# Rows by one-hot product or by gather: a fifteenth picked table and dot products of one sample per 32-column tile in a recommendation tower

## The chip, the cores and the metric

The program runs on one NeuronCore of one Trainium2 chip. The metric is the device time of one execution in microseconds (us); most executions of one kernel agree within some tenths of a per cent to a per cent. The engines are PE (TensorE: matmuls; PEld are its weight loads), DVE (VectorE), ACT (ScalarE), POOL (GpSimd) and SP (SyncE, which here only issues DMAs).

## The reference, cut to what matters

For 512 samples, one row of 128 numbers is taken from each of 32 tables (1000 to 125000 rows each), all pairs of the 32 rows are multiplied, and three dense layers follow.

```python
e = jnp.stack([tbl_0[ids[:, 0]], tbl_1[ids[:, 1]], ...], axis=1)   # (512, 32, 128)
dot = jnp.einsum('bnd,bmd->bnm', e, e)
z = dot[:, iu, ju]                                # the 496 pairs with i < j
h = jnp.concatenate([z, dense_ctx], axis=1)       # (512, 512)
h = jnp.maximum(h @ W_top1 + b_top1, 0.0)         # (512, 512)
h = jnp.maximum(h @ W_top2 + b_top2, 0.0)         # (512, 256)
y = h @ W_top3                                    # (512, 1)
```

## The kernel before, in words

All in f32, with `emb` [128, 512 samples, 32 features] in SBUF as the place where the rows meet, the 128 numbers of a row along the partitions. Rows get there on two ways.

**Picked tables** (`PICK` = 14, the smallest: eleven of 1000 rows in 8 chunks of 128, three of 1250 rows in 10 chunks). The whole table is loaded (`table_load`, L230 to L235 on SP), split into a high part (`split_high`, ACT, `copy` at L417) and a low part (`split_low`, DVE, L309). For each chunk a one-hot matrix [128 rows of the table, 512 samples] is made, and PE multiplies high and low with it (`pick`, L557 and L559). `BY_ACT[t]` of a table's one-hot chunks are made in two steps, compared on DVE into f16 (`make_narrow`, L336, one instruction a chunk) and copied to f32r by ACT (L438, one instruction for all); the others are made by DVE directly (L326, up to three chunks an instruction). The products land in `two_ps`, two tables to a pair of banks, and ACT copies them to `emb`: two tables at once (`pick_out`), and the last two one by one (`pick_alone`).

**Gathered tables** (the other 18). POOL gathers 128 rows an indirect DMA (L300), 72 in all: for each block of 128 samples one tile of two gathers (tables 17 and 18, one table each, `lone0`, `lone1`, `MORE` = 2) and four tiles of four gathers (32 samples x 16 tables). PE turns a tile round by transposes (`turn`, L567; the last tile in two halves, L579) and ACT copies it to `emb` (`emb_out`). There are 20 tiles (`NB`); four are held at once, so a tile's gathers wait for the turn of the tile four before. Tiles 0 to 12 are turned between the picked tables, tile 13 (`TURNED`) right before the dot products, the others after dot group 3, after group 5 and so on.

**Dot products.** The 512 samples are 8 groups of 64, two groups a block. A matmul takes two samples at once: stationary and moving are the same [128, 64], the output is 64 x 64, of which the two 32 x 32 squares on the diagonal are used; `tile_position` alternates between the two 64-column halves of the array (`dot_pairs`, L599). In the trace each such f32 matmul stands as two weight loads and two matmul instructions, so a group is 64 matmul instructions. ACT copies the first half of a group out of PSUM and DVE the second (`copy_dots`, L191). The squares are stored to DRAM (`dots_store`, L195) and read back skewed (`pairs_load`, L201) so that the pairs of a block lie along partitions. For blocks 0, 1 and 3 SP and ACT issue half of the stores and loads each, for block 2 SP all of them. Both issue in program order and wait in between (`block_out`, `block_in` on SP; `half_out`, `half_in` on ACT), ACT with its copies between them.

ACT's order in the middle is written out by hand:

```python
dots_out(0); dots_out(1); half_out(0); emb_out(TURNED); dots_out(2); dots_out(3); half_in(0)
for k in range(TURNED + 1, NB - 5): emb_out(k)
half_out(1); dots_out(4); dots_out(5); emb_out(NB - 5); emb_out(NB - 4); half_in(1); dots_out(6)
```

and PE's is: groups 0 to 3, turns of tiles 14 up to `NB - 6`, groups 4 and 5, turns of tiles 15 and 16, the first half of group 6, layer 1 of blocks 0 and 1 (`sum1`, L618), tiles 17 and 18, the rest of the dots with the last tile in two halves and layer 1 of block 2 in between, layer 2 of blocks 0 to 2 (L629), layer 1 of block 3, and the rest of layers 2 and 3 (L634).

Of the kernel before, what the change touches and what calls it, by code (L numbers as in the profile page):

```python
# [5 lines left out]
B, F, D = 512, 32, 128  # L6
# [3 lines left out]

PICK = 14
PICKED = sorted(range(F), key=lambda f: (ROWS[f], f))[:PICK]
GATHERED = [f for f in range(F) if f not in PICKED]
# [21 lines left out]

BY_ACT = [2, 4, 5, 5, 5, 5, 5, 5, 5, 5, 5, 6, 6, 6]

ALONE, AHEAD = 2, 2

TWOS = -(-PICK // 2)  # L40
# [5 lines left out]
GRP, BLK = 64, 128  # L46
# [3 lines left out]
TB, SUB = 4, 32  # L50
# [20 lines left out]

def build(nc, row_ids, pick_ids, tables, lone0, lone1, picked, context, w1, w2, small, y):
    f32, f32r, i32, i16 = mybir.dt.float32, mybir.dt.float32r, mybir.dt.int32, mybir.dt.int16
# [3 lines left out]
    with ctx:  # L77
# [8 lines left out]

        lone = [lone0, lone1]
        ident = sb("ident", [P, P], f32)
# [16 lines left out]

        dot_sb = home
        pairs = sb("pairs", [P, BLOCKS, 4, PC, BLK // 4], f32)
# [80 lines left out]
        def copy_dots(copy, grp, j):  # L188

            at = GRP // 4 * (grp % 2) + GRP // 8 * j  # L190
            return copy(dot_sb[:, grp // 2 % 2, :, at:at + GRP // 8],  # L191
                        dot_ps[grp % 2][j][:, :].rearrange("p (g c) -> p c g", c=2 * F))

        def dots_store(queue, r, s):
            queue.dma_start(dot_out[r][s, 0:F * F, :].rearrange("(a j) g -> a j g", j=F),  # L195
                            dot_sb[32 * s:32 * s + 32, r % 2, F * (s % 2):F * (s % 2) + F, :]
                            ).then_inc(dots_stored[r], 16)
# [18 lines left out]
        def copy_last_dots(copy, half):  # L216

            at = BLK // 4 - GRP // 8 + GRP // 16 * half
            return copy(dot_sb[:, LAST % 2, :, at:at + GRP // 16],
                        last_dot_ps[half][:, 0:B // 2].rearrange("p (g c) -> p c g", c=2 * F))  # L220

# [62 lines left out]
        def _(pool):  # L284
# [7 lines left out]
            for k in range(NB):  # L292
# [4 lines left out]
                for i in range(TILES[k]):  # L297
                    c = TILE0[k] + i
                    one_table = k % BANKS == 0
                    pool.indirect_dma_start(  # L300
                        rows[:, k % ROWS_HELD, i, :], None, lone[i] if one_table else tables,
                        bass.IndirectOffsetOnAxis(ap=id_sb[:, 0, c:c + 1] if one_table else row_no[:, c:c + 1], axis=0)
# [112 lines left out]
        def _(act):  # L415
# [63 lines left out]
            for t in range(PICK):  # L479
                if t + 2 < PICK:  # L480
                    make_onehots(t + 2)
                if t >= PICK - 2:
                    pick_alone(t)
                elif t % 2:
                    pick_out(t // 2)
# [57 lines left out]
        def _(pe):  # L543
# [39 lines left out]
            def dot(grp, j):  # L583
# [3 lines left out]
                if grp >= 2:  # L587
                    if j == 0:
                        pe.wait_ge(dots_act, grp - 1)
                    else:  # L590
                        pe.wait_ge(dots_dve, grp - 1)
                dot_pairs(dot_ps[grp % 2][j], GRP * grp + GRP // 2 * j, GRP // 4)

            def dot_pairs(bank, b0, n):
                for i in range(n):
                    g, h = divmod(i, 2)
                    e = emb[:, b0 + 2 * i:b0 + 2 * i + 2, :].rearrange("p b f -> p (b f)")
                    out = bank[64 * h:64 * h + 64, 64 * g:64 * g + 64]
                    last = pe.matmul(out, e, e, start=True, stop=True, tile_position=(0, 64 * h))  # L599
                last.then_inc(dots, 1)  # L600

            def last_dot(half):
# [4 lines left out]
                else:  # L607
                    pe.wait_ge(emb_ready, NB)
                    pe.wait_ge(dots_dve, GROUPS - 2)
                dot_pairs(last_dot_ps[half], B - SUB + SUB // 2 * half, GRP // 8)  # L610

# [96 lines left out]
def layout(inputs):  # L708
# [25 lines left out]
    for a in range(F - 1):  # L734
# [12 lines left out]
        "tables": np.concatenate([tbl[f] for f in GATHERED[:4 * TB]]),  # L747
        "lone0": tbl[GATHERED[4 * TB]],
        "lone1": tbl[GATHERED[4 * TB + 1]],
        "picked": np.concatenate([np.pad(tbl[f], ((0, P * k - ROWS[f]), (0, 0))) for f, k in zip(PICKED, KR)]),  # L750
# [17 lines left out]
```

## Time and profile before

| what | us |
|---|---|
| median of 3 runs (lowest, highest) | 122.01 (120.56, 122.34) |
| the profiled execution's own time | 121.89 |
| its span, first to last instruction | 120.1 |

The profile is of one execution. Times in its rows are us from the span's start. A group row gives busy time and the mean of one in ns; a timeline row start, length, engine, line, operation, out<-in and how many instructions of a kind were merged. An engine's matmuls are pipelined, so the length of a merged row reaches to the end of its last instruction, and the pace is the distance from start to start. A name ending in q is the sequencer of an engine, which issues DMAs.

### The profile page before, as it was taken

How to read it: one execution, taken by the hardware profiler on the slowest of the kernel's cores; microseconds unless marked ns; L12 is line 12 of the kernel's file. 1: busy time of each engine (PE TensorE's matmuls, PEld its weight loads, DVE VectorE, ACT ScalarE, POOL GpSimd, SP SyncE). 2: the span in 40 equal slices, each digit the busy share in tenths (PEclk: the TensorE clock that was granted, in tenths of full speed). 3: DMA queues.
4: the chain of work that ended last, by engine and by line, in shares of the span. 5: the costliest groups of instructions: out<-in, count | busy, mean ns of one | idle time of the engine just before them, and what ended most of it. 6: DMA issues, size and time to landing. Idle time of an engine off the chain costs nothing.

```text
span 120.1 us, 2592 instructions
## 1 busy us (share of the span) xinstructions
PE 107.9 (90%) x1008; PEld 89.3 (74%) x1008; DVE 77.3 (64%) x162; ACT 71.7 (60%) x75; POOL 72.0 (60%) x80
## 2 busy tenths in 40 slices
PE   0395799999999999999999999999679999999993
PEld 0372588888778678767676888999579989989971
DVE  1999999999999999999999700442201251134112
ACT  4259999999999899899976515150721032100231
POOL 2767777777777777777777777777777700000000
PEclk9999999999999999999999999999999999999999
DMA  3997767567568558659894112183748430243000
GB/s 94 227 328 245 231 254 213 152 228 241 117 231 265 158 158 288 173 215 271 185 382 141 44 51 63 45 231 96 229 142 244 124 95 0 44 143 81 0 0 1
DMA packets 10991, 19.29 MB, mean 161 GB/s; under 512 B 2386, under 2 KB 7378, under 8 KB 10979
## 3 DMA queue, kind: packets, MB, share of 16 engines
q1 hardware_dynamic: 7234, 12.96, 34.1%
q0 software_dynamic: 2304, 4.72, 15.1%
q10 hardware_dynamic: 1440, 1.44, 3.5%
q8 instruction: 8, 0.13, 0.4%
q14 instruction: 5, 0.03, 0.1%
HBM read 17.02 MB, written 2.13 MB: 159 GB/s over the span
## 4 chain that ended last, share of the span: by engine, by line
PE 43%; ACT 8%; DVE 6%; issue 6%; DMA 4%; ACTq 2%
PE two_ps L618 10%; PE two_ps L557 7%; PE two_ps L559 6%; ACT emb L417 5%; PE free_ps L599 4%; PE two_ps L599 4%; DMA dot_out<-home 4%; PE free_ps L629 4%; PE two_ps L629 2%; DVE low L309 2%; PE turn_ps L567 2%; DVE narrow L336 2%; ACT high L417 2%; PE two_ps L634 2%; ACTq L201 2%
## 5 line engine op out<-in xcount | busy, mean ns | idle before, releaser
L300 POOL DMA_INDIRECT rows<-tables,row_no x64 | 63.3, 988 | 19.5 <-issue 19.2
L557 PE MATMUL two_ps<-onehot,high 128*128 128x512 f32 x118 | 49.3, 418 | 8.0 <-DVE low L309 7.7
L559 PE MATMUL two_ps<-onehot,low 128*128 128x512 f32 x118 | 47.0, 398 | 0.0
L557 PEld LDWEIGHTS two_ps<-onehot,high 128*128 128x128 f32 x118 | 22.6, 192 | 17.0 <-DVE low L309 7.4
L438 ACT ACTIVATE onehot<-narrow 128x2560 fp32r<-128x2560 f16 (+3 forms) x15 | 32.5, 2172 | 1.4 <-DVE narrow L336 1.4
L559 PEld LDWEIGHTS two_ps<-onehot,low 128*128 128x128 f32 x118 | 22.8, 193 | 4.1
L326 DVE TENSOR_TENSOR onehot<-pick_id,free_ps 128x1536 fp32r<-128x1536 int16 (+2 forms) x16 | 23.0, 1441 | 0.0
L336 DVE TENSOR_SCALAR narrow<-pick_id,own_row 128x512 f16<-128x512 int16 x69 | 21.6, 376 | 0.0
L309 DVE TENSOR_TENSOR low<-home,high 128x512 fp32r<-128x512 f32 (+1 forms) x33 | 20.7, 632 | 0.0
L417 ACT ACTIVATE high<-home 128x1024 fp32r<-128x1024 f32 (+2 forms) x17 | 16.2, 953 | 3.7 <-DMA home<-picked 3.6
L417 ACT ACTIVATE emb<-turn_ps 128x512 f32<-128x512 f32 (+1 forms) x20 | 10.9, 552 | 12.6 <-PE turn_ps L567 6.2
L340 DVE TENSOR_SCALAR h<-two_ps,small_sb 128x128 f32<-128x128 f32 x15 | 4.3, 345 | 13.4 <-PE two_ps L618 12.5
L618 PE MATMUL two_ps<-pairs,w_sb 128*128 128x128 f32 x104 | 12.8, 278 | 0.0
L618 PEld LDWEIGHTS two_ps<-pairs,w_sb 128*128 128x128 f32 x104 | 12.1, 192 | 0.2
L417 ACT ACTIVATE emb<-two_ps 128x1024 f32<-128x1024 f32 (+1 forms) x8 | 8.9, 1110 | 5.2 <-PE two_ps L559 5.2
L300 POOL DMA_INDIRECT rows<-lone,id_sb x8 | 7.9, 989 | 4.0 <-issue 1.8
L599 PE MATMUL free_ps<-emb 128*64 128x64 f32 x272 | 9.2, 224 | 1.2 <-ACT emb L417 1.2
L567 PE MATMUL turn_ps<-ident,rows 128*128 128x128 f32 x68 | 10.1, 274 | 0.0
L599 PEld LDWEIGHTS free_ps<-emb 128*64 128x64 f32 x272 | 8.4, 138 | 2.2 <-ACT emb L417 1.9
L191 DVE COPY home<-free_ps 128x512 f32<-128x512 f32 x4 | 2.8, 691 | 10.8 <-PE free_ps L599 10.8
L567 PEld LDWEIGHTS turn_ps<-ident,rows 128*128 128x128 f32 x68 | 8.2, 140 | 1.8
L599 PE MATMUL two_ps<-emb 128*64 128x64 f32 x240 | 8.1, 223 | 1.0 <-ACT emb L417 1.0
(37 smaller groups left out, 53.3 us busy)
## 6 DMA issues: line engine op xcount, KB each, us to landing
home<-picked SPq DMA_DIRECT2D x10, 512.0 KB, 4.1
home<-picked SPq DMA_DIRECT2D x3, 640.0 KB, 4.6
pick_id<-pick_ids SPq DMA_DIRECT2D x12, 128.0 KB, 4.1
w_sb<-w SPq DMA_DIRECT2D x3, 512.0 KB, 6.1
dot_out<-home SPq DMA_DIRECT2D x10, 128.0 KB, 2.4
rows<-tables,row_no POOLq DMA_INDIRECT x64, 3.4
dot_out<-home ACTq DMA_DIRECT2D x6, 128.0 KB, 2.6
pairs<-dot_out SPq DMA_DIRECT2D x10, 64.0 KB, 2.1
```

The costliest lines, as they stand in the source:

```text
L300: pool.indirect_dma_start(rows[:, k % ROWS_HELD, i, :], None, lone[i] if one_table else tables, bass.IndirectOffsetOnAxis(ap=id_sb[:, 0, c ...
L309: dve.tensor_tensor(low[:, at, a:b], table[:, at, a:b], high[:, at, a:b], ALU.subtract).then_inc(low_ready, 1)
L326: dve.tensor_tensor(onehot[:, c % HOT:c % HOT + n, :], ids, own, ALU.is_equal).then_inc(onehot_dve, n)
L336: dve.tensor_scalar(narrow[:, t % 2, n, :], pick_id[:, t % IDS_HELD, :], own_row[:, i, k:k + 1], None, ALU.is_equal).then_inc(narrow_ready, 1)
L417: return act.activation(out, in_, ACT.Copy)
L438: act.activation(onehot[:, at:at + n, :], narrow[:, t % 2, n0:n0 + n, :], ACT.Copy).then_inc(onehot_act, n)
L557: pe.matmul(out, high[:, at, D * k:D * (k + 1)], onehot[:, c % HOT, :], start=(k == 0), stop=False)
L559: pe.matmul(out, low[:, at, D * k:D * (k + 1)], onehot[:, c % HOT, :], start=False, stop=(k == KR[t] - 1)).then_inc(picked_done, 1)
L567: last = pe.transpose(turn_ps[k % 2][:, i * P:(i + 1) * P], rows[:, k % ROWS_HELD, i, :], ident[:, :])
L599: last = pe.matmul(out, e, e, start=True, stop=True, tile_position=(0, 64 * h))
L618: last = pe.matmul(h1_ps[r][n], w1_sb[:, c, n * P:(n + 1) * P], pairs[:, r:r + 1, :, c, :], start=(c == 0), stop=(c == PC - 1))
L629: return pe.matmul(h2_ps[part][n], w2_sb[:, c, n * P:(n + 1) * P], h1[:, c, samples(part)], start=(c == 0), stop=(c == N1 - 1))
```

## The change

- `PICK` is 15, and `BY_ACT` gives ACT six instead of five chunks of tables 3, 5, 7 and 9, seven instead of six of tables 11 and 13, and six of the new table 14 (10 chunks). The last three tables are copied out one by one.
- Seventeen tables are gathered, so the first tile of each block is one gather: 68 in all. `TURNED` is 14, so tile 14 is turned before the dot products, and the loops over tiles `TURNED + 1` to `NB - 6` are empty.
- A dot product matmul takes one sample: [128, 32] by [128, 32], output 32 x 32, on one of four 32-column tiles of the array in turn. There are twice as many of them; nothing off the diagonal is made, and the copies out of PSUM are half as large. `home`, the buffer of the squares, keeps its size; only its first 32 of 64 columns are used for them.

```diff
--- before.py
+++ after.py
@@ -8,7 +8,7 @@
         1250, 12500, 1250, 1250, 1250, 12500, 12500, 1000, 1000, 1000, 1250, 1250, 1000, 1000,
         1000, 1250, 1250, 1250]
 
-PICK = 14
+PICK = 15
 PICKED = sorted(range(F), key=lambda f: (ROWS[f], f))[:PICK]
 GATHERED = [f for f in range(F) if f not in PICKED]
 SLOTS = GATHERED + PICKED
@@ -33,7 +33,7 @@
 LOWS = [cut(KR[0], [PIECE])] + [cut(k, LOW_CUT) for k in KR[1:]]
 LOW0 = [sum(len(p) for p in LOWS[:t]) for t in range(PICK + 1)]
 
-BY_ACT = [2, 4, 5, 5, 5, 5, 5, 5, 5, 5, 5, 6, 6, 6]
+BY_ACT = [2, 4, 5, 6, 5, 6, 5, 6, 5, 6, 5, 7, 6, 7, 6]
 
 ALONE, AHEAD = 2, 2
 
@@ -69,7 +69,7 @@
 PARTS = [(0, 2), (2, 3), (3, 4)]
 
 
-def build(nc, row_ids, pick_ids, tables, lone0, lone1, picked, context, w1, w2, small, y):
+def build(nc, row_ids, pick_ids, tables, lone, picked, context, w1, w2, small, y):
     f32, f32r, i32, i16 = mybir.dt.float32, mybir.dt.float32r, mybir.dt.int32, mybir.dt.int16
     ALU = mybir.AluOpType
     ACT = mybir.ActivationFunctionType
@@ -84,7 +84,6 @@
         def sem(name):
             return ctx.enter_context(nc.semaphore(name))
 
-        lone = [lone0, lone1]
         ident = sb("ident", [P, P], f32)
         id_sb = sb("id_sb", [P, 2, TILE0[NB]], i32)
         row_no = sb("row_no", [P, TILE0[NB]], i32)
@@ -103,7 +102,7 @@
         narrow = sb("narrow", [P, 2, NARROW, B], mybir.dt.float16)
 
 
-        dot_sb = home
+        dot_sb = home[:, :, 0:F, :]
         pairs = sb("pairs", [P, BLOCKS, 4, PC, BLK // 4], f32)
         w1_sb = sb("w1_sb", [P, PC, H1], f32)
         w2_sb = sb("w2_sb", [P, N1, H2], f32)
@@ -189,11 +188,11 @@
 
             at = GRP // 4 * (grp % 2) + GRP // 8 * j
             return copy(dot_sb[:, grp // 2 % 2, :, at:at + GRP // 8],
-                        dot_ps[grp % 2][j][:, :].rearrange("p (g c) -> p c g", c=2 * F))
+                        dot_ps[grp % 2][j][:, 0:B // 2].rearrange("p (g c) -> p c g", c=F))
 
         def dots_store(queue, r, s):
             queue.dma_start(dot_out[r][s, 0:F * F, :].rearrange("(a j) g -> a j g", j=F),
-                            dot_sb[32 * s:32 * s + 32, r % 2, F * (s % 2):F * (s % 2) + F, :]
+                            dot_sb[32 * s:32 * s + 32, r % 2, :, :]
                             ).then_inc(dots_stored[r], 16)
 
         def pairs_load(queue, r, q):
@@ -217,7 +216,7 @@
 
             at = BLK // 4 - GRP // 8 + GRP // 16 * half
             return copy(dot_sb[:, LAST % 2, :, at:at + GRP // 16],
-                        last_dot_ps[half][:, 0:B // 2].rearrange("p (g c) -> p c g", c=2 * F))
+                        last_dot_ps[half][:, 0:B // 4].rearrange("p (g c) -> p c g", c=F))
 
         block = ctx.enter_context(nc.Block())
 
@@ -298,7 +297,7 @@
                     c = TILE0[k] + i
                     one_table = k % BANKS == 0
                     pool.indirect_dma_start(
-                        rows[:, k % ROWS_HELD, i, :], None, lone[i] if one_table else tables,
+                        rows[:, k % ROWS_HELD, i, :], None, lone if one_table else tables,
                         bass.IndirectOffsetOnAxis(ap=id_sb[:, 0, c:c + 1] if one_table else row_no[:, c:c + 1], axis=0)
                     ).then_inc(late_rows_in if k == NB - 1 and i >= TB // 2 else rows_in[k % ROWS_HELD], 16)
 
@@ -479,7 +478,7 @@
             for t in range(PICK):
                 if t + 2 < PICK:
                     make_onehots(t + 2)
-                if t >= PICK - 2:
+                if t >= 2 * TWOS - 4:
                     pick_alone(t)
                 elif t % 2:
                     pick_out(t // 2)
@@ -589,14 +588,14 @@
                         pe.wait_ge(dots_act, grp - 1)
                     else:
                         pe.wait_ge(dots_dve, grp - 1)
-                dot_pairs(dot_ps[grp % 2][j], GRP * grp + GRP // 2 * j, GRP // 4)
-
-            def dot_pairs(bank, b0, n):
+                dot_each(dot_ps[grp % 2][j], GRP * grp + GRP // 2 * j, GRP // 2)
+
+            def dot_each(bank, b0, n):
                 for i in range(n):
-                    g, h = divmod(i, 2)
-                    e = emb[:, b0 + 2 * i:b0 + 2 * i + 2, :].rearrange("p b f -> p (b f)")
-                    out = bank[64 * h:64 * h + 64, 64 * g:64 * g + 64]
-                    last = pe.matmul(out, e, e, start=True, stop=True, tile_position=(0, 64 * h))
+                    g, s = divmod(i, 4)
+                    e = emb[:, b0 + i, :]
+                    last = pe.matmul(bank[F * s:F * s + F, F * g:F * g + F], e, e, start=True, stop=True,
+                                     tile_position=(0, F * s))
                 last.then_inc(dots, 1)
 
             def last_dot(half):
@@ -607,7 +606,7 @@
                 else:
                     pe.wait_ge(emb_ready, NB)
                     pe.wait_ge(dots_dve, GROUPS - 2)
-                dot_pairs(last_dot_ps[half], B - SUB + SUB // 2 * half, GRP // 8)
+                dot_each(last_dot_ps[half], B - SUB + SUB // 2 * half, GRP // 4)
 
             def dot_group(grp):
                 dot(grp, 0)
@@ -745,8 +744,7 @@
         "pick_ids": np.ascontiguousarray(np.broadcast_to(
             np.ascontiguousarray(ids[:, PICKED].T).view(np.int16)[:, ::2], (P, PICK, B))),
         "tables": np.concatenate([tbl[f] for f in GATHERED[:4 * TB]]),
-        "lone0": tbl[GATHERED[4 * TB]],
-        "lone1": tbl[GATHERED[4 * TB + 1]],
+        "lone": tbl[GATHERED[4 * TB]],
         "picked": np.concatenate([np.pad(tbl[f], ((0, P * k - ROWS[f]), (0, 0))) for f, k in zip(PICKED, KR)]),
         "context": np.ascontiguousarray(context),
         "w1": np.ascontiguousarray(w1.reshape(F, 4, PC, H1).transpose(1, 0, 2, 3).reshape(P, PC, H1)),
```

## Rows read from the trace of the kernel before

**Rows 1.** The page's line of engines: busy time, share of the span, instructions.

```profile
PE 107.9 (90%) x1008; PEld 89.3 (74%) x1008; DVE 77.3 (64%) x162; ACT 71.7 (60%) x75; POOL 72.0 (60%) x80
```

**Rows 2.** By stretch: its us, busy us (xcount) of PE, PEld, DVE, ACT, POOL; clock, DMA.

```profile
12.80:36.00 23.20, 23.13 (x109) 18.61 (x110) 23.20 (x44) 23.20 (x20) 17.93 (x18) 1.00 0.65 203
36.00:66.90 30.90, 30.12 (x136) 22.53 (x134) 30.90 (x57) 27.66 (x24) 23.58 (x25) 1.00 0.70 217
```

**Rows 3.** Timeline of PE, last picked table, turns, first dot products.

```profile
66.84 0.47 PE L557 MATMUL two_ps<-onehot,high 128*128 128x512 f32 x1
...
71.49 1.03 PE L567 MATMUL turn_ps<-ident,rows 128*128 128x128 f32 x8
72.79 2.09 PE L599 MATMUL free_ps<-emb 128*64 128x64 f32 x64 [0.27 <-ACT emb L417]
74.70 2.04 PE L599 MATMUL two_ps<-emb 128*64 128x64 f32 x64
```

**Rows 4.** Timeline of DVE, the last table but one (10 chunks).

```profile
58.81 1.85 DVE L336 TENSOR_SCALAR narrow<-pick_id,own_row 128x512 f16<-128x512 int16 x6
...
61.19 1.74 DVE L326 TENSOR_TENSOR onehot<-pick_id,free_ps 128x1536 fp32r<-128x1536 int16 x1
...
64.08 1.06 DVE L309 TENSOR_TENSOR low<-home,high 128x256 fp32r<-128x256 f32 x2
```

**Rows 5.** Timeline of the SP queue, stores and loads of the squares.

```profile
77.56 0.82 SPq L195 DMA_DIRECT2D dot_out<-home  x2
82.44 1.88 SPq L201 DMA_DIRECT2D pairs<-dot_out  x2
84.42 0.84 SPq L195 DMA_DIRECT2D dot_out<-home  x2
88.41 1.45 SPq L201 DMA_DIRECT2D pairs<-dot_out  x2
89.95 1.78 SPq L195 DMA_DIRECT2D dot_out<-home  x4
...
103.71 0.78 SPq L195 DMA_DIRECT2D dot_out<-home  x2
106.82 0.79 SPq L201 DMA_DIRECT2D pairs<-dot_out  x2
```

**Rows 6.** The chain that ended last, in order of time: start, length, what.

```profile
76.78 0.70 DVE home L191
...
87.67 1.15 PE free_ps L599 x32
88.82 7.47 PE two_ps L618 x64
...
105.23 3.46 PE free_ps L629 x16
```

**Rows 7.** Timeline of POOL, the last gather.

```profile
95.36 0.95 POOL L300 DMA_INDIRECT rows<-tables,row_no  x1 [0.30 <-issue]
```

**Rows 8.** Groups by line and shape: busy, mean ns of one, idle before.

```profile
L417 ACT ACTIVATE emb<-turn_ps 128x512 f32<-128x512 f32 x15 | 9.0, 604 | 12.5 <-PE turn_ps L567 6.2 <-issue 4.2 <-DVE home L191 2.0
...
L438 ACT ACTIVATE onehot<-narrow 128x3072 fp32r<-128x3072 f16 x2 | 5.6, 2782 | 0.3 <-DVE narrow L336 0.3
...
L417 ACT ACTIVATE high<-home 128x1280 fp32r<-128x1280 f32 x3 | 3.9, 1288 | 0.0
...
L417 ACT ACTIVATE emb<-two_ps 128x512 f32<-128x512 f32 x2 | 2.2, 1098 | 5.2 <-PE two_ps L559 5.2
...
L219 DVE COPY home<-two_ps 128x256 f32<-128x256 f32 x1 | 0.4, 415 | 0.0
```

**Rows 9.** Timeline of PE, the first 14 ns of the dot products.

```profile
72.79 0.28 PE L599 MATMUL free_ps<-emb 128*64 128x64 f32 x2 [0.27 <-ACT emb L417]
```

**Rows 10.** DMA queues and issues (KB each, us to landing).

```profile
q8 instruction: 8, 0.13, 0.4%
...
pairs<-dot_out SPq DMA_DIRECT2D x10, 64.0 KB, 2.1
```

## The prediction

> **What bounds the kernel now.** I read the engines' line of the page first, then the busy time by stretch, then the timelines of PE, VectorE and the SP queue around the places where one stage hands over to the next, and the chain of waits last. The reader is to see three stages with three different limits.
>
> In the picking stage nobody has room. Between 36 and 66.9 us VectorE is busy for 30.90 of 30.90 us, PE for 30.12 and ScalarE for 27.66; between 12.8 and 36 us ScalarE too has no gap [rows 1, 2]. One table of ten chunks costs PE 4.65 us (66.84 to 71.49) [rows 3] and VectorE 5.6 us (58.81 to 64.08, and 0.3 for the first of the two instructions at 64.08) [rows 4].
>
> In the middle a chain of transfers sets the pace, though PE looks busy. The block of groups 0 and 1 is copied out (76.78), stored from 77.56, its pairs are loaded when the store has landed (82.44); block 1 is stored at 84.42 and loaded at 88.41, block 2 stored at 89.95 [rows 5, 6]. ScalarE issues half of it and sits in these waits with the tile copies queued behind, so the dot products at 87.67, which need two of those copies, can't start before. Behind them PE runs two layer-1 blocks in 7.47 us [rows 6], the second of which needs the pairs of block 1.
>
> The tail is PE's: from 88.82 to the end the chain is PE instructions almost alone. The gathers, whose last is issued at 95.36, are just ahead of it [rows 6, 7].
>
> The profiled execution took 121.89 us for a span of 120.1, so 1.79 us lie around the span; the median of the runs is 122.01. I sum against the span.
>
> **The fifteenth table.** It adds ten chunks, so ten times two matmuls on PE: 4.65 us by the last table's stretch [rows 3]. On VectorE it adds a ten-chunk table, 5.6 us, and the new shares take some back. Each of the four tables of eight chunks that gives ScalarE six instead of five drops one one-hot row of 1.74 / 3 = 0.58 us (three at 61.19) and adds one narrow row of 1.85 / 6 = 0.31: 0.27 net, and the two tables with seven give about as much: 6 x 0.27 = 1.6 us [rows 4]. VectorE's work grows by 4.0 us. Both engines grow by like amounts. How much of the 1.6 us comes early enough to remove PE's pauses? PE pauses 0.78 us in the long stretch [rows 2], but six narrow rows of the new table now stand ahead of the splits of the table before it, and push them back 1.8 us. So the bounds for the end of picking are +3.9 (PE's chunks less all its pauses) and +4.65; I take +4.6, nearest to PE's own row. Dot products then start at 72.79 + 4.6 = 77.4.
>
> ScalarE pays 0.46 us for each chunk more (2782 ns for six) [rows 8]: 6 x 0.46 = 2.8, besides the new table's own 2.8 for one-hots, 1.3 for its high half and 1.1 for a copy out [rows 8]. It has 3.24 us of gaps in the long stretch and the 4.6 us by which the stage grows [rows 2]. Over the stage that covers it; whether it does so at each table the sums can't say, as ScalarE has no gap at all before 36 us. If the cover goes, PE waits for one-hots, and a tenth of a us on each of the ten tables from there on is 1 us at the end. I cost it at nothing and keep +1 for the range.
>
> **The gathers.** Four fewer at 0.95 + 0.30 us: the last is issued near 90.4 rather than 95.36 [rows 7]. PE's tail doesn't wait for it now, so this is worth nothing by itself; it only removes four transposes of about 0.13 us (eight in 1.03) [rows 3], which I leave in the rounding. Tile 14 is now turned before the first dots, so its copy no longer stands between the load and the store on ScalarE.
>
> **The dot products.** Before, a group of 64 samples is 64 matmul instructions of 64 columns and takes 1.91 us (72.79 to 74.70), 30 ns each [rows 3]. Two of them, on the two halves of the array, run at once: one is some 0.21 us long (2.09 less 63 x 0.030), and the first two are both over 0.28 us after the first began [rows 3, 9]. Afterwards a group is 128 instructions of 32 columns on four quarters. No row shows four at once. Bounds: as streaming halves per instruction and twice as many run together, a quarter of the time each, so 0.95 us a group; or the same time per instruction, 3.8 us. I take 1.05, near the lower bound, since the overlap that it needs is the one that the rows show. The Trainium skill, "TensorE: Matmul & The Clock Gate", section "Wait — 56ns, not 53.3ns?", speaks against that: it gives a least start-to-start of about 25 ns however few the columns. By it the 1024 instructions would take an estimated 25.6 us, where my sum has 8.4. By that rule the trace disagrees for two tiles (the pair within 0.28 us).
>
> The copies out halve: 128x256 on VectorE took 415 ns against 0.70 at 76.78 [rows 6, 8].
>
> **The sum along the chain**, transfers as long as they were:
> - Groups 0 and 1: 77.4 + 2.1 = 79.5. Copy 0.42 and about 0.1 to issue: the store of block 0 begins at 80.0 (it was 77.56: +2.4).
> - Store 4.88 (77.56 to 82.44): 84.9. Issue of the loads 1.98 (82.44 to 84.42): 86.9. ScalarE then issues its stores (0.9, as SP at 84.42), copies the halves of two groups (about 0.3 each, half the size of the 0.6 us copy of rows 8) and tiles 15 and 16 (0.3 for the one gather, 0.6 for four): the dots of 87.67 start at 89.3. Groups 2 to 5 (4.2 us) end near 84 and the turns after them near 85, so PE stands some 4 us: most of what the faster dots save is spent here.
> - Those dots 0.6, layer 1 of block 0 half of 7.47: 93.6.
> - Store of block 1 from 86.9, 3.99 (84.42 to 88.41): 90.9. Issue 1.54 (to 89.95): 92.4. Landing 2.1 [rows 10]: pairs at 94.5. This is later than 93.6, so it is what layer 1 of block 1 waits for: it ends at 98.2. Before, the two ended at 88.82 + 7.47 = 96.29: +1.9.
> - Then one group's worth of dots (1.91 to 1.05, -0.85) and half a group's in the last two (-0.45): +0.6 at 105.23.
> - The rest is unchanged; the last store and load (103.71, 106.82) stay under PE's second layer.
>
> Span 120.7, time 122.5 us.
>
> **Rivals.**
> A, transfers as short as the last round's. The store took 3.11 us there and its loads were issued in 0.8 [rows 5]; with both rounds so, the pairs of block 1 are there at 80.0 + 2 x (3.11 + 0.8) + 2.1 = 89.9, and PE, released by ScalarE at 86.3, does dots and layer 1 until 94.4: -1.9, and -1.3 in the tail: span 116.9, time 118.7. Against it: the gathers run until 90.4, and each of the three rounds that ran beside them took 3.99 to 4.88 us.
>
> B, a group takes as long as before. Either only two tiles run at once, or instructions can't be brought in fast enough. For the latter: 8 packets of instructions, 0.4% of 16 engines over 120.1 us, are 0.96 us each; they bring PE's 2016 instructions, some 252 a packet, and a new group is 256 [rows 1, 10]. So a packet would be needed every 1.05 us, and with any latency on each it can't be had. The Trainium skill ("Runtime: NRT & Kernel Launch", "Instruction fetch mechanics") says that the sequencer fetches blocks of 256 instructions while executing the current one, and calls the cost mostly hidden; no row here shows it at this rate, and if it holds, the skill leaves my sum as it is. With 1.91 us a group the store begins at 81.7, the pairs of block 1 land at 96.2, layer 1 ends at 99.9 (+3.6) and nothing comes back in the tail: span 123.7, time 125.5. This one is slower than before. Each 0.1 us on a group is 0.2 in front and 0.15 in the tail, so it takes the sum past 2.4 us of loss (0.6 + 5 x 0.35) from about 1.55 us a group.
>
> C, the same time per instruction, 30 ns. Groups of 3.8 us: PE then has 1024 x 30 = 30.7 us of dots instead of 15.3, and the middle is PE's alone: 120.1 + 4.6 + 15.4, less some pauses that fill up, a time near 140. The 25 ns of the Trainium skill's page named above would give an estimated 137. Against it stands the overlapping pair.
>
> **How the numbers follow.** Forecast 0.55 (own range 121 to 124, from the +1 of ScalarE and from 1 us either way on the two stores), A 0.15, B 0.22, C 0.08. About 2% (2.4 us) is what a measurement of this kernel can tell from no change. Faster by more than that is most of A: 0.13. Slower: B, C and a little of the forecast's upper end: 0.27. The remainder, 0.60, is within. The range goes from 119.3, most of A's side out, to 126.0, which holds B and leaves out C.
>
> **What would show it.** Right: first dots near 77.4; groups about 1.05 us apart where nothing else waits; PE idle for some 4 us just before the dots that stood at 87.67, ended by ScalarE's tile copies; the second layer-1 block waiting on a load. VectorE without a gap in picking. Wrong: groups near 1.9 or 3.8 us (B, C); first dots later than 78.5 (ScalarE is the bound in picking); a chain after the change that runs through PE alone from 77 to the end (A).

## The result, and the profile after

The changed kernel takes 135.49 us (median of 10 runs, 134.18 to 137.44) where the kernel before takes 121.91 (10 runs, 120.56 to 122.34): a ratio of 1.112, with an interval from 1.107 to 1.117. The forecast was 122.5 us and no measurable change. Single executions can fall in a slower state, which the ratios and their intervals leave out and the medians do not. The profiled execution took 135.94 us for a span of 134.1, so 14.0 us of span were added to the 120.1 of before.

The engines' line of the page answers to [rows 1]: PE has half as many instructions again and 3.9 us more busy time, in a span that is 14.0 us longer. PE stands more. Two rows of the page's slices (busy tenths, and the granted clock in tenths, 3.35 us each) show where:

```profile
PE 111.8 (83%) x1536; PEld 93.8 (70%) x1536; DVE 78.7 (59%) x177; ACT 79.0 (59%) x78; POOL 70.9 (53%) x76
...
PE   0595999999999988898998966625388999999992
...
PEclk9999999999999999999999996555555799999999
```

From the 24th slice (77 us) on PE's row falls to 6, then as low as 2 and 3 tenths, and from the 25th on the clock goes down to its lower level (0.5, 1.2 GHz), until about 105 us. That is the stretch of the dot products. The timeline of PE of the changed kernel (start, length, line, what, count; in brackets the idle time before it and what ended it) answers to [rows 3] and to the PE pieces of [rows 6]:

```profile
77.39 1.77 PE L597 MATMUL free_ps<-emb 128*32 128x32 f32 x128 [0.28 <-ACT emb L416]
79.20 0.39 PE L597 MATMUL two_ps<-emb 128*32 128x32 f32 x19
81.11 1.82 PE L597 MATMUL two_ps<-emb 128*32 128x32 f32 x108 [1.51 <-issue]
82.69 0.24 PE L597 MATMUL free_ps<-emb 128*32 128x32 f32 x1
82.71 0.24 PE L597 MATMUL two_ps<-emb 128*32 128x32 f32 x1
82.71 0.54 PE L597 MATMUL free_ps<-emb 128*32 128x32 f32 x18
84.98 1.77 PE L597 MATMUL free_ps<-emb 128*32 128x32 f32 x108 [1.73 <-issue]
...
89.79 1.66 PE L597 MATMUL two_ps<-emb 128*32 128x32 f32 x107 [2.66 <-issue]
...
93.28 1.67 PE L597 MATMUL free_ps<-emb 128*32 128x32 f32 x108 [1.56 <-issue]
...
97.58 1.72 PE L597 MATMUL two_ps<-emb 128*32 128x32 f32 x112 [2.37 <-issue]
...
101.25 1.12 PE L597 MATMUL free_ps<-emb 128*32 128x32 f32 x64 [0.69 <-ACT emb L416]
102.30 8.83 PE L617 MATMUL two_ps<-pairs,w_sb 128*128 128x128 f32 x64
...
112.25 0.76 PE L597 MATMUL free_ps<-emb 128*32 128x32 f32 x64 [0.25 <-ACT emb L416]
112.86 0.75 PE L597 MATMUL two_ps<-emb 128*32 128x32 f32 x64
...
118.74 1.46 PE L628 MATMUL free_ps<-h,w_sb 128*128 128x256 f32 x6
```

Three things are to be seen. The first group (64 samples, 128 instructions) runs in 1.8 us without a stop. Then PE stops in the middle of a group, 19 instructions into the second, for 1.51 us, and the profile names no releaser: "issue" is time in which it waited for nothing that the profile shows. In all it stops five times, 1.51 to 2.66 us each and 9.83 in all, and between two stops there are 127 or 128 matmul instructions in the trace (108 + 1 + 1 + 18 the first time). With the weight loads and PE's waits for semaphores counted in, the trace has exactly 256 of PE's instructions from each stop to the next. From one start behind a stop to the next it is 3.87, 4.81, 3.49 and 4.30 us, 4.12 in the mean. And at 112.25, where PE has just spent its time in longer instructions, half a group of 64 instructions takes 0.61 us (to 112.86), 9.5 ns each, where a single one is listed with over 0.2 us: the tiles do overlap.

The added 14.0 us, place by place, against [rows 3, 6] and these lines of PE's timeline, three of the kernel before and one of the changed one:

```profile
96.13 1.04 PE L567 MATMUL turn_ps<-ident,rows 128*128 128x128 f32 x8
97.42 1.15 PE L599 MATMUL free_ps<-emb 128*64 128x64 f32 x32 [0.25 <-ACT emb L417]
105.07 3.62 PE L629 MATMUL free_ps<-h,w_sb 128*128 128x256 f32 x16
```
```profile
110.96 1.04 PE L566 MATMUL turn_ps<-ident,rows 128*128 128x128 f32 x8
```

- first dot products 72.79 to 77.39: +4.6;
- from there to the dots that stood at 87.67 and now stand at 101.25: 14.88 to 23.86, +9.0;
- those dots and two blocks of layer 1, 87.67 to 96.13 and 101.25 to 110.96: +1.25;
- from the next dots, which began at 97.42 and now at 112.25, to the second layer, 105.07 and 118.74: 7.65 to 6.49, -1.2. The rest is +0.3.

SP's queue answers to [rows 5]; the store of block 0 stood at 77.56 there, and was forecast for 80.0:

```profile
83.59 0.82 SPq L194 DMA_DIRECT2D dot_out<-home  x2
87.08 1.65 SPq L200 DMA_DIRECT2D pairs<-dot_out  x2
92.06 0.78 SPq L194 DMA_DIRECT2D dot_out<-home  x2
95.67 0.82 SPq L200 DMA_DIRECT2D pairs<-dot_out  x2
99.87 1.72 SPq L194 DMA_DIRECT2D dot_out<-home  x4
```

The store of block 0 lasts 3.49 us (83.59 to 87.08, 4.88 before), so this transfer is no slower. The transfers start late: block 1 is stored 4.98 us behind the loads of block 0 (87.08 to 92.06), where before it was 1.98, because its dot products end only near 91.5.

### The profile page after: what moved, and what is told of

Its sections match the earlier page's. It is cut to its first block, busy times and chain, and to the rows that moved or that the text cites. A ratio compares the mean times of both kernels' runs of the same rounds, so it can differ in the third digit from the quotient of the medians.

```text
span 134.1 us, 3673 instructions
## 1 busy us (share of the span) xinstructions
PE 111.8 (83%) x1536; PEld 93.8 (70%) x1536; DVE 78.7 (59%) x177; ACT 79.0 (59%) x78; POOL 70.9 (53%) x76
## 4 chain that ended last, share of the span: by engine, by line
PE 43%; ACT 28%; issue 18%; DVE 6%; DMA 2%; SPq 0%; ACTq 0%
ACT onehot L437 13%; PE two_ps L617 10%; ACT emb L416 9%; ACT high L416 6%; PE free_ps L597 6%; PE two_ps L556 6%; PE two_ps L597 5%; PE two_ps L558 5%; PE free_ps L628 3%; DVE narrow L335 2%; DVE onehot L315 2%; PE two_ps L628 2%; DMA home<-picked 2%; DVE low L308 2%; PE two_ps L633 2%
## 5 line engine op out<-in xcount | busy, mean ns | idle before, releaser
L556 PE MATMUL two_ps<-onehot,high 128*128 128x512 f32 x128 | 52.8, 412 | 8.8 <-DVE low L308 6.6
L558 PE MATMUL two_ps<-onehot,low 128*128 128x512 f32 x128 | 51.3, 400 | 0.0
L437 ACT ACTIVATE onehot<-narrow 128x3072 fp32r<-128x3072 f16 (+5 forms) x16 | 38.1, 2391 | 0.0
L335 DVE TENSOR_SCALAR narrow<-pick_id,own_row 128x512 f16<-128x512 int16 x81 | 24.7, 368 | 0.0
L416 ACT ACTIVATE emb<-turn_ps 128x512 f32<-128x512 f32 (+2 forms) x20 | 11.6, 583 | 12.0 <-PE turn_ps L566 10.1
L416 ACT ACTIVATE emb<-two_ps 128x1024 f32<-128x1024 f32 (+1 forms) x9 | 12.9, 1430 | 2.1 <-PE two_ps L558 2.1
L597 PE MATMUL two_ps<-emb 128*32 128x32 f32 x480 | 8.0, 229 | 6.6 <-issue 6.5
L597 PE MATMUL free_ps<-emb 128*32 128x32 f32 x544 | 8.6, 225 | 4.6 <-issue 3.3
L597 PEld LDWEIGHTS two_ps<-emb 128*32 128x32 f32 x480 | 7.1, 141 | 7.2 <-issue 7.1
L597 PEld LDWEIGHTS free_ps<-emb 128*32 128x32 f32 x544 | 7.6, 136 | 6.0 <-issue 3.7
```

The lines of the kernel that those rows point to most:

```text
L335: dve.tensor_scalar(narrow[:, t % 2, n, :], pick_id[:, t % IDS_HELD, :], own_row[:, i, k:k + 1], None, ALU.is_equal).then_inc(narrow_ready, 1)
L416: return act.activation(out, in_, ACT.Copy)
L437: act.activation(onehot[:, at:at + n, :], narrow[:, t % 2, n0:n0 + n, :], ACT.Copy).then_inc(onehot_act, n)
L556: pe.matmul(out, high[:, at, D * k:D * (k + 1)], onehot[:, c % HOT, :], start=(k == 0), stop=False)
L558: pe.matmul(out, low[:, at, D * k:D * (k + 1)], onehot[:, c % HOT, :], start=False, stop=(k == KR[t] - 1)).then_inc(picked_done, 1)
L597: last = pe.matmul(bank[F * s:F * s + F, F * g:F * g + F], e, e, start=True, stop=True, tile_position=(0, F * s))
```

## The experiments

The theory: PE's instructions arrive in blocks of 256, and one block takes about 4 us to arrive. The old dot products need 256 instructions in 3.74 us (twice 1.87, by the starts in the timeline of e1 below), the new ones in 1.8, so PE runs dry once a block. Its rivals: the new matmuls are slow in themselves (few columns, or tiles in each other's way); the lowered clock is the cause; or the loss is in the picking.

**e1, the change with the dot products of before.**

```diff
-                dot_each(dot_ps[grp % 2][j], GRP * grp + GRP // 2 * j, GRP // 2)
+                dot_pairs(dot_ps[grp % 2][j], GRP * grp + GRP // 2 * j, GRP // 4)
```

(and `last_dot`, the copies and the store as before)

> The kernel after with the dot products of before (two samples a matmul, 64-column halves); fifteen tables, 68 gathers and the new shares stay. Theory F (PE's instructions arrive in blocks of 256, about 4 us each, so more instructions in the dots cost time whatever they stream): no stall of over 1 us without a releaser in the dots, groups 1.9 us apart, granted clock 1.0 throughout, first dots at 77.4, time 124 to 126. Rival S (matmuls on 32-column tiles are slow by themselves): the same here. Rival P (the longer picking stage is what costs): still 130 or more.

Measured: 125.80 us, ratio 1.034 (1.023 to 1.045), span 123.9. The timeline of PE:

```profile
77.58 2.09 PE L598 MATMUL free_ps<-emb 128*64 128x64 f32 x64 [0.28 <-ACT emb L416]
79.50 2.04 PE L598 MATMUL two_ps<-emb 128*64 128x64 f32 x64
81.36 2.04 PE L598 MATMUL free_ps<-emb 128*64 128x64 f32 x64
83.23 2.04 PE L598 MATMUL two_ps<-emb 128*64 128x64 f32 x64
85.52 2.08 PE L598 MATMUL free_ps<-emb 128*64 128x64 f32 x64 [0.25 <-ACT home L416]
```

No stop at "issue", and the first dots stand within 0.2 us of where the changed kernel has them. So the picking costs some 4 us (3.6 by the medians, 4.1 by the ratio) and the dot products the remaining 9.5 to 10.

**e2, the kernel before with the new dot products alone.**

```diff
-                dot_pairs(dot_ps[grp % 2][j], GRP * grp + GRP // 2 * j, GRP // 4)
+                dot_each(dot_ps[grp % 2][j], GRP * grp + GRP // 2 * j, GRP // 2)
```

> The kernel before with the dot products of one sample per 32-column tile alone; fourteen tables, 72 gathers, the old shares. Theory F: stalls of 1.5 to 2.7 us every 128 matmul instructions of the dots, the granted clock falls to half behind the first of them, time 129 to 133 (the loss of the change less the 4.6 us of the fifteenth table, which hides a part of it). Rival P: no slower than before, 120 to 123.

Measured: 130.70 us, ratio 1.065 (1.051 to 1.079): by the ratio some 8 us for this part alone. With the 4.1 of e1 that is 12.1 of the 13.6 us; the parts nearly add up. Its timeline of PE:

```profile
72.63 1.80 PE L598 MATMUL free_ps<-emb 128*32 128x32 f32 x126 [0.26 <-ACT emb L417]
...
74.28 0.85 PE L598 MATMUL two_ps<-emb 128*32 128x32 f32 x40
76.56 1.03 PE L598 MATMUL two_ps<-emb 128*32 128x32 f32 x86 [1.43 <-issue]
77.45 0.81 PE L598 MATMUL free_ps<-emb 128*32 128x32 f32 x42
80.14 1.39 PE L598 MATMUL free_ps<-emb 128*32 128x32 f32 x85 [1.88 <-issue]
```

The first stop comes after 170 instructions (126 + 4 in pieces + 40), not after 147. Counted in the trace from the program's start, loads and waits included, it is the same place, behind 961 of PE's instructions: with 14 tables the dots begin 46 instructions earlier, as many as 23 of their matmuls with the loads. The stops belong to the place in the program, not to the sample that is computed there.

**e5, the changed kernel with 32 small matmuls more at PE's start** (their result isn't used).

```diff
+            for _ in range(32):
+                pe.matmul(turn_ps[0][0:32, 0:32], ident[:, 0:32], ident[:, 0:32], start=True, stop=True)
```

> The kernel after with 32 small matmuls more (128 PE instructions with their loads) at the very start, where PE waits for VectorE. Theory F: the block borders move by 128 instructions, so the first stall comes after 83 matmul instructions of the dots (147 after the change), and the next ones every 128; time within 2 us of after. Rival: the stalls belong to the dots themselves (banks, groups, waits): still after 147.

Measured: 136.79 us, ratio 1.127 (1.113 to 1.141). The timeline of PE:

```profile
78.17 2.04 PE L597 MATMUL free_ps<-emb 128*32 128x32 f32 x128 [0.27 <-ACT emb L416]
80.01 1.52 PE L597 MATMUL two_ps<-emb 128*32 128x32 f32 x83
83.29 0.65 PE L597 MATMUL two_ps<-emb 128*32 128x32 f32 x45 [1.76 <-issue]
...
86.72 0.81 PE L597 MATMUL free_ps<-emb 128*32 128x32 f32 x44 [1.41 <-issue]
```

The first stop was expected after 83 instructions and came after 211 (128 + 83), one block later. The borders did move, by the 64 matmul records (modulo 128) that the edit puts in front: 147 less 64 is 83. But the border at 83 is passed without a stop, as the changed kernel passes the one at 19: the block that begins there had arrived during the slower matmuls of the picking. The position of the stops thus follows the count of instructions, and the supply runs one block ahead, no more that could be seen.

The trace of the changed kernel shows what PE waits for. It holds the time of every DMA packet, and the instruction queue q8 has 12 of 16 KB, one to each 256 of PE's 3151 instructions (8 for 2092 in the kernel before, 6 for 1615 in e12 below). Around the five stops, in us:

| PE enters the block before | packet begins | packet ends | PE goes on behind the stop |
|---|---|---|---|
| 77.54 | 78.86 | 79.84 | 81.11 |
| 81.11 | 82.36 | 83.61 | 84.98 |
| 84.98 | 87.39 | 88.36 | 89.79 |
| 89.79 | 90.91 | 92.06 | 93.28 |
| 93.28 | 95.17 | 96.13 | 97.58 |

A packet begins 1.1 to 2.4 us after PE has entered a block, takes 1.0 to 1.3 us, and PE goes on 1.2 to 1.5 us after its end. In e2, e3, e5 and e11 too, each of these stops ends 1.2 to 1.6 us after a packet has ended. Together that is the 3.5 to 4.8 us a block: one block at a time is brought in, while PE works on the block before, and what limits it is the whole round, not the packet's own time. In the kernel before the packets end at 75.81 and 80.30 and PE reaches the borders at 77.74 and 82.03, 1.9 and 1.7 us later: the old dots ran just short of a stop.

The same times fit the border that e5 passes without a stop: the packet had ended at 76.05, and PE reached the border at 79.35.

**e3, as e1, but each matmul split in two, one sample's 32 weight columns at a time, with both samples' 64 columns streamed.**

```diff
-                    out = bank[64 * h:64 * h + 64, 64 * g:64 * g + 64]
-                    last = pe.matmul(out, e, e, start=True, stop=True, tile_position=(0, 64 * h))
+                    for s in (2 * (i % 2), 2 * (i % 2) + 1):
+                        out = bank[F * s:F * s + F, 64 * (i // 2):64 * (i // 2) + 64]
+                        last = pe.matmul(out, emb[:, b0 + 2 * i + s % 2, :], e, start=True, stop=True,
+                                         tile_position=(0, F * s))
```

> As e1_old_dots, but each matmul split in two: one sample stationary on a 32-column tile, the same two samples moving (64 columns). Twice the instructions of e1, the same columns streamed per quarter or half of the array in total, the same result and the same copies. Theory F: stalls every 128 matmul instructions as after, half clock, time 134 to 139. Theory that streaming sets the pace: as e1, within 1 us.

Measured: 135.87 us (4 runs, 134.21 to 136.55; the kernel before beside it 122.19). Each instruction streams as many columns as in e1; only the number of instructions is the changed kernel's, and so is the time. The timeline of PE:

```profile
78.27 2.14 PE L598 MATMUL free_ps<-emb 128*32 128x64 f32 x125 [0.28 <-ACT emb L416]
...
81.75 1.75 PE L598 MATMUL two_ps<-emb 128*32 128x64 f32 x108 [1.04 <-issue]
...
85.86 2.36 PE L598 MATMUL free_ps<-emb 128*32 128x64 f32 x107 [1.90 <-issue]
...
90.46 3.10 PE L598 MATMUL two_ps<-emb 128*32 128x64 f32 x107 [1.69 <-issue]
...
101.98 7.41 PE L618 MATMUL two_ps<-pairs,w_sb 128*128 128x128 f32 x64
```

The stops are there again, behind the same counts of instructions, four of the five (the fourth border, at 93.9, is passed without one). The granted clock is 1.0 until 86.7, behind the first two stops, and 0.5 until 93.5. Layer 1 takes 7.41 us here, at full clock, and 8.83 in the changed kernel, yet the two kernels are about equally slow: the clock isn't what makes the 10 us. In the changed kernel it falls at 81.4, when PE has stood at its first stop, and costs some 1.4 us in layer 1. It is a consequence.

**e4, e1 with the old shares of the first 14 tables, and e6, the kernel before with the new shares.**

```diff
-BY_ACT = [2, 4, 5, 6, 5, 6, 5, 6, 5, 6, 5, 7, 6, 7, 6]
+BY_ACT = [2, 4, 5, 5, 5, 5, 5, 5, 5, 5, 5, 6, 6, 6, 6]
```
```diff
-BY_ACT = [2, 4, 5, 5, 5, 5, 5, 5, 5, 5, 5, 6, 6, 6]
+BY_ACT = [2, 4, 5, 6, 5, 6, 5, 6, 5, 6, 5, 7, 6, 7]
```

> e1_old_dots (fifteen tables, old dot products) with the old shares: ScalarE copies five of eight chunks and six of ten, VectorE makes the others. If the new shares relieve the bound of picking, the first dots come later than e1's 77.6, by up to 1.6 us (VectorE's sum), time up to 127.4. If ScalarE had become the bound in e1, they come no later or earlier: 124.5 to 126.

> The kernel before with the new shares alone (fourteen tables, old dots). If VectorE is the bound: first dots earlier than 72.8 by 0.5 to 1 us, time 121 to 121.7. If ScalarE becomes the bound: later by 0.5 to 1 us, 122.5 to 123.

Measured: e4 127.12 us, ratio 1.047 (1.038 to 1.057); its first dots stand at 78.84, against 77.58 in e1. So at fifteen tables the new shares are worth 1.26 us in front. e6 took 122.34 us, ratio 1.012 (1.003 to 1.020), its first dots at 72.94, where the kernel before has 72.79: with fourteen tables they are worth nothing, or lose a little.

**e10, e1 with the pairs of picked tables at even columns of the embeddings, and e11, the same in the changed kernel.** With 17 tables gathered, the pairs of picked tables begin at column 17; here a table that is copied alone takes column 17, and the pairs begin at 18.

```diff
-SLOTS = GATHERED + PICKED
+ALONE_T = PICK - 3
+SLOTS = GATHERED + [PICKED[ALONE_T]] + PICKED[:ALONE_T] + PICKED[ALONE_T + 1:]
...
-                copy(emb[:, :, GF + t0:GF + t1],
+                copy(emb[:, :, GF + 1 + t0:GF + 1 + t1],
```

(and `pick_alone` to match)

> e1_old_dots with the slots in another order: with 17 gathered tables the pairs of picked tables are written to odd columns of emb (17 and 18, ...); here a table that is copied alone takes column 17 and the pairs begin at 18. If the odd column makes the pair copies longer (1.6 us on the mean against 1.1 before) and ScalarE is the bound of picking in e1, the pair copies fall to 1.1 us and the first dots come 0.5 to 1.5 us earlier than 77.6, time 124.3 to 125.3. If the longer copies come from something else: as e1, 125.8.

> The kernel after with the even slots of e10. Theory F: first dots earlier as in e10, the stalls of the dots remain, time 134 to 135.

Measured: e10 125.12 us, ratio 1.026 (1.024 to 1.028); e11 135.72 us, ratio 1.114 (1.112 to 1.116). The groups by shape (busy time and mean ns of one, idle before), first of the changed kernel, then of e10; the kernel before has 1114 ns for this shape:

```profile
L416 ACT ACTIVATE emb<-two_ps 128x1024 f32<-128x1024 f32 x6 | 9.4, 1567 | 0.0
```
```profile
L417 ACT ACTIVATE emb<-two_ps 128x1024 f32<-128x1024 f32 x6 | 7.0, 1163 | 0.0
```

A pair copied to an odd column takes ScalarE 0.4 us more here. Without that the first dots of e10 stand at 77.11 instead of 77.58, a little less than the 0.5 us expected at least. The gain in time over e1 is not settled (the intervals overlap), and in e11, where the dots set the end, there is none, though its first dots come 0.8 us earlier (76.61); 134 to 135 was expected.

**e8, e9, e12 and e13: fewer instructions, by 16-bit embeddings.** A float32 matmul leaves two records, a 16-bit one leaves one. e8 is the kernel before, e9 is e1 with 15 tables, both in bfloat16; e12 is e10 and e13 the kernel before in float16. The edit is one type (`bfloat16` in e8 and e9):

```diff
-        emb = sb("emb", [P, B, F], f32)
+        emb = sb("emb", [P, B, F], mybir.dt.float16)
```

> The kernel before with emb kept in bf16, so that a dot product matmul is one weight load and one matmul instruction instead of two each: half the instructions and half the streaming, the same 64-column halves; the dot products are rounded to bf16 inputs. Theory F: no stall without a releaser, since a group is 64 PE instructions, groups of about 0.5 to 1.0 us; the chain of transfers then sets the pace and the time falls by 3 to 5 us, 117 to 119. If the middle is set by transfers alone, less: 120 to 121.

> e1_old_dots (fifteen tables, 68 gathers, the new shares) with emb in bf16 as in e8. It has the group time that the prediction put for the changed kernel without the instructions that hold it up, so it tests the rest of the sum: first dots at 77.4, PE idle for some 3 to 5 us before the first half of group 6, time 121 to 123.5. If it comes out above 125, the sum was wrong beyond the group time.

> e10 with emb in f16: a dot product matmul is one weight load and one matmul instruction, so a group is 64 PE instructions instead of 128 (after: 256); the dot products are rounded to f16 inputs. It takes the place of e9, where the odd columns of 16-bit numbers made the pair copies 2.9 us. First dots near 78, groups of about 0.55 us where nothing waits, no stall without a releaser of over 1 us, PE idle for some 3 to 5 us before the first half of group 6: time 120.5 to 123. If the rest of the predicted sum was wrong too, above 125.

> e8_before_onepass with f16 instead of bf16, for the better rounding at the same shapes: as e8, 118 to 119.5, faster than both kernels.

Measured: e8 118.61 us, ratio 0.979 (0.973 to 0.985); e9 133.57, 1.097 (1.085 to 1.108); e12 123.57 (10 runs, 121.95 to 125.07), 1.008 (1.004 to 1.013); e13 118.78, 0.974 (0.971 to 0.977).

e9, expected at 121 to 123.5, was slowed by something else. Its pairs go to an odd column of 16-bit numbers, at 2883 ns a copy, and its first dots stand at 88.26, 10.7 us later than in e1; e12, with even columns, has 1116. The two groups by shape, e9 first:

```profile
L416 ACT ACTIVATE emb<-two_ps 128x1024 bf16<-128x1024 f32 x6 | 17.3, 2883 | 0.0
```
```profile
L417 ACT ACTIVATE emb<-two_ps 128x512 f16<-128x512 f32 x3 | 7.7, 2580 | 0.2 <-PE two_ps L559 0.2
L417 ACT ACTIVATE emb<-two_ps 128x1024 f16<-128x1024 f32 x6 | 6.7, 1116 | 0.0
```

e12 is the nearest to the change as I had priced it: fifteen tables, and groups that take 0.5 to 0.7 us where I had 1.05. It came out a little above the 120.5 to 123 expected. The timeline of PE of e12:

```profile
79.17 0.69 PE L599 MATMUL free_ps<-emb 128*64 128x64 f16 x32 [1.62 <-ACT emb L417]
79.70 0.67 PE L599 MATMUL two_ps<-emb 128*64 128x64 f16 x32
...
83.48 0.77 PE L599 MATMUL free_ps<-emb 128*64 128x64 f16 x32 [1.64 <-ACT home L417]
...
90.37 0.64 PE L599 MATMUL free_ps<-emb 128*64 128x64 f16 x16 [4.91 <-ACT emb L417]
```

No stop at "issue". Instead PE stands 4.91 us before the dots of 90.37, until ScalarE's tile copy: the pause of "some 4 us" that the prediction had there. In e13, the same with fourteen tables, PE waits too, for ScalarE and for the gathered rows:

```profile
81.28 0.64 PE L599 MATMUL two_ps<-emb 128*64 128x64 f16 x16 [2.06 <-ACT emb L417]
...
83.87 1.12 PE L567 MATMUL turn_ps<-ident,rows 128*128 128x128 f32 x4 [1.33 <-DMA rows<-tables,row_no]
```

So with fast dots the middle belongs to the transfers and to ScalarE, and of the dots' saving only some 3 us come out at the end. A part is lost to the clock: after these pauses the two blocks of layer 1 take 9.60 us in e13 at a mean granted clock of 0.75, for 7.47 before at 1.0. e13 beats both kernels, where 16-bit inputs to the dot products will do.

## Why the prediction was wrong

**The step that failed** is the price of a group of dot products: "I take 1.05, near the lower bound, since the overlap that it needs is the one that the rows show." The overlap is there (9.5 ns an instruction at 112.25), but where instructions don't arrive any faster a group takes a block's 4.1 us. Both of my bounds, 0.95 and 3.8 us, were made of the matmul's own time, and the mean found lies outside them. With it, "Groups 2 to 5 (4.2 us) end near 84" became 99.3, and the chain of transfers, from which the sum was made, was no longer the bound.

**Rival B** had the mechanism: its text divides PE's instructions by the packets of the instruction queue, finds some 252 in each, and says that one packet per group is needed. Then it priced the group at 1.91 us, as before, without a reason from this mechanism. What the rows of before did allow is a bound on one side: the old dots take 256 instructions in twice 1.91 = 3.8 us without a stop, so a block may cost anything up to that and not be seen. The packets' times in the trace of before give the other side: in its dots they end 1.8 to 2.6 us after PE has entered the block before. By that a group of 256 instructions could hardly take less than 1.8 us, and from 1.55 the prediction's own sum has a loss of 2.4 us. With that end in the range a time near 140 (C's sum, which has 3.8 us a group) would have belonged to B too. The queue's row on the changed kernel's page:

```profile
q8 instruction: 12, 0.20, 0.6%
```

That is 0.6% of 16 engines over 134.1 us, 12.9 us for 12 packets, 1.07 us each. A packet's own time is a quarter of the 4.12 us between blocks; the rest lies before it (1.1 to 2.4 us from PE's entry into a block to the packet's begin) and behind it (1.2 to 1.5 us until PE goes on), as the table under e5 has it. What is done in these two spans the trace doesn't show. The Trainium skill ("Runtime: NRT & Kernel Launch", "Instruction fetch mechanics") says that blocks of 256 instructions are fetched while the current one executes, and that crossing a border is mostly hidden. The block's size agrees with the stops, 256 apart. The hiding doesn't hold here: from the second border of the dots on, each of five borders in a row cost 1.5 to 2.7 us.

**Rival C** came near in time (140 against 135.5), for another reason. It had 30 ns for each instruction, and within a block they start 14 ns apart and less. The 25 ns of the Trainium skill's page ("TensorE: Matmul & The Clock Gate", "Wait — 56ns, not 53.3ns?") are not seen either: 64 instructions start within 0.61 us.

**The fifteenth table** was right in size: first dots forecast at 77.4, found at 77.39. The reason was half right, and that the two numbers agree so closely is luck. I costed ScalarE at nothing, with +1 us if its cover goes. It went, as the busy time by stretch (in the order of [rows 2]) and a row of the waits (total us, times, longest) of the changed kernel show:

```profile
36.00:66.90 30.90, 29.11 (x136) 23.16 (x135) 30.90 (x63) 30.90 (x24) 23.66 (x24) 1.00 0.72 237
```
```profile
PE two_ps L556 <- ACT onehot L437: 2.2, 5, 0.8
```

ScalarE has no gap left in the long stretch, where it had 3.24 us, and PE does a us less than before. One cause is the pairs at odd columns, six copies at 0.45 us more, which I took at the price of before. The new shares, to which I gave 1.6 us of VectorE's work, brought the first dots forward by 1.26.

**The tail** was right: -1.3 forecast, -1.2 found. That the gathers were worth nothing there, as forecast, is not shown; no run took them alone.

**The sum along the chain** comes near when its one wrong term is put right: e12 has fast groups and takes 123.57 us for a forecast of 122.5. That it comes so near is partly luck, since e12 differs from the sum in two ways that cancel. Its groups take 0.53 us (79.17 to 79.70) and not 1.05, which by the sum's own slope (0.35 us of time for each 0.1) is worth 1.8; and its first dots are 1.8 us later than forecast (79.17). Most of that delay is PE's wait for ScalarE's last copy, 1.62 us where e1 has 0.28; a single table's copy takes 2.58 us there for 1.1. Its store of block 0 stands at 81.34 for 80.0. The wait of the second layer-1 block for a load is not seen: the 64 matmuls run through from 90.94, in 8.58 us for 7.47, the granted clock being 0.5 until 93.4, behind the pause of 4.91 us.

**Rival A** found no support: with e12's fast groups the store of block 0 took 4.10 us and its loads 1.77 to issue (81.34, 85.44, 87.21), not 3.11 and 0.8.

## What to carry to other kernels

Count the instructions that an engine needs per us as you count its columns: here 256 PE instructions, weight loads included, could be had about every 4.1 us (3.5 to 4.8), and a long stretch that ran through them faster gave it all back. Cutting the small matmuls into smaller tiles doubled the number of instructions and lost in the long stretch; in the tail, where longer instructions stand between, it gained 1.2 us. Operands of 16 bits, which leave one record in place of two and make each dot shorter, gained some 3 us with fourteen tables. The times of the instruction queue's packets stand in the trace: read them where an engine waits for "issue". And when the number of tables that come by one way changes, look at which column the copies then begin.

## What the runs showed of the hardware that was not expected

- PE's instruction stops: 256 of PE's instructions apart (loads and waits included), behind the same counts from the program's start (961, 1217 and so on) in the changed kernel, e2, e3 and e11, and in e5 from 1217 on; each ends 1.2 to 1.6 us after a packet of the instruction queue.
- In the changed kernel, e10, e9 and e12: a ScalarE copy of two tables' columns (128x1024) into two of every 32 float32 columns took 1.57 us from an odd column and 1.16 from an even one; into 16-bit columns 2.88 from an odd one and 1.12 from an even one, and of a single 16-bit column 2.58.
- In the changed kernel PE's granted clock went to 0.5 (1.2 GHz) at 81.4 us, just after PE's first stop, and came back to 1.0 at 105.3, in layer 1.
